# A two-layer graph network: six sets of gathered rows in layer 0 instead of four, leaky ReLU in place

### What does this kernel compute?

```python
def layer0(node_states, edges, kernel, kernel_attention):
    src, dst = edges[:, 0], edges[:, 1]
    h = node_states @ kernel
    logits = leaky_relu((concat([h[src], h[dst]], -1) @ kernel_attention)[:, 0], negative_slope=0.2)
    scores = exp(clip(logits, -2.0, 2.0))
    alpha = scores / segment_sum(scores, src)[src]
    return segment_sum(h[dst] * alpha[:, None], src)

def layer1(x, src, dst, edge_weight, edge_attr, ...):
    C = 0.5 * (cos(edge_weight * pi / CUTOFF) + 1.0)
    Wf = (tanh(edge_attr @ W_f1 + b_f1) @ W_f2 + b_f2) * C[:, None]
    agg = segment_sum((x @ W_in)[src] * Wf, dst)
    return tanh(agg @ W_out + b_out) @ W_lin + b_lin

x = layernorm(x + layer0(x, (src, dst), ...))
x = layernorm(x + layer1(x, ...))
```

### What does the change do?

`SLOTS` goes from 4 to 6, for the gathered rows and for the windows of source terms. To make room in SBUF, the leaky ReLU overwrites its input `z` (the tile `bent` is gone), and `w_in` is loaded into the tile of `kT`, which has been read by then. The add of ScalarE for set n, which writes `z`, now waits for the exponential of set n - 2 instead of its leaky ReLU. More slots need more semaphores, so four pairs of semaphores in each of the two general paths for graphs that fit no window (`attend_any`, `convolve_any`, not executed with these inputs) become single ones.

```diff
-SLOTS = 4
+SLOTS = 6
...
-        w_in_sb = one("w_in_sb", [P, D])
...
-        work = one("work", [P, 8, UNIT * WIN0])
+        work = one("work", [P, 6, UNIT * WIN0])
...
-        ones = one("ones", [P, P])
+        ones, w_in_sb = one("ones", [P, P]), kT
...
-        z, bent, grown, mask = (... for k in range(4))
+        z, grown, mask = (... for k in range(3))
...
                 dve.wait_ge(z_ready, n + 1)
-                reached(dve, grown_ready, n - 1)
-                nc.vector.scalar_tensor_tensor(out=bent[q], in0=z[q], scalar=0.2, in1=z[q], op0=ALU.mult,
+                nc.vector.scalar_tensor_tensor(out=z[q], in0=z[q], scalar=0.2, in1=z[q], op0=ALU.mult,
                                                op1=ALU.max).then_inc(bent_ready, 1)
...
                 act.wait_ge(uw_in[j], 16 * (n // SLOTS + 1))
-                reached(act, bent_ready, n - 1)
+                reached(act, grown_ready, n - 1)
...
-                nc.scalar.activation(grown[q], bent[q], ACT.Exp, bias=c["minus_two"][:, 0:1]).then_inc(grown_ready, 1)
+                nc.scalar.activation(grown[q], z[q], ACT.Exp, bias=c["minus_two"][:, 0:1]).then_inc(grown_ready, 1)
```

More of the change, by code:

```diff
@@ L266, in attend @@
         u_out = shares_uw[0:1, 0:NB * P]
-        z, bent, grown, mask = ([work[:, 2 * k + q, :].rearrange("p (t x) -> p t x", t=UNIT) for q in range(2)] for k in range(4))
+        z, grown, mask = ([work[:, 2 * k + q, :].rearrange("p (t x) -> p t x", t=UNIT) for q in range(2)] for k in range(3))
         rows_flat, work_flat = rows_all[:].rearrange("p j t x -> p (j t x)"), work[:].rearrange("p k x -> p (k x)")
@@ L911, in attend_any @@
         ids_in = sem("ids_in")
-        ids_ready, halves_ready, keys_ready, equal_ready = (sems(n) for n in ("ids_ready", "halves_ready", "keys_ready", "equal_ready"))
+        ids_ready, halves_ready, keys_ready, equal_ready = (sem(n) for n in ("ids_ready", "halves_ready", "keys_ready", "equal_ready"))
         gathered, clipped, scored, weighted, summed, sums_ready = (
@@ L929, in _ @@
                 for q in range(2):
-                    gate(pool, c, ids_ready[q], it + 1)
+                    gate(pool, c, ids_ready, it * 2 + q + 1)
                     gate(pool, c, weighted[q], it)
@@ L957, in _ @@
                     nc.vector.tensor_copy(dst_i[q][:], dst_all[:, cols])
-                    nc.vector.tensor_copy(src_i[q][:], src_all[:, cols]).then_inc(ids_ready[q], 1)
+                    nc.vector.tensor_copy(src_i[q][:], src_all[:, cols]).then_inc(ids_ready, 1)
                     nc.vector.tensor_copy(src_f[q][:], src_all[:, cols])
@@ L963, in _ @@
                     nc.vector.tensor_copy(hl[q][:, 0, :], hi_i[q][:])
-                    nc.vector.tensor_copy(hl[q][:, 1, :], lo_i[q][:]).then_inc(halves_ready[q], 1)
+                    nc.vector.tensor_copy(hl[q][:, 1, :], lo_i[q][:]).then_inc(halves_ready, 1)
                 for q in range(2):
-                    dve.wait_ge(keys_ready[q], it + 1)
+                    dve.wait_ge(keys_ready, it * 2 + q + 1)
                     dve.wait_ge(summed[q], it)
@@ L971, in _ @@
                             op0=ALU.is_equal, op1=ALU.mult, accum_out=cnt[q][:, u:u + 1])
-                    last.then_inc(equal_ready[q], 1)
+                    last.then_inc(equal_ready, 1)
                     own.inc(nc.vector.tensor_scalar(away[q][:], src_f[q][:], c["spare_row"][:, 0:1], None, ALU.subtract))
                     own.wait(dve)
-                    dve.wait_ge(equal_ready[q], it + 1)
+                    dve.wait_ge(equal_ready, it * 2 + q + 1)
                     own.inc(nc.vector.scalar_tensor_tensor(out=z[q][:], in0=cnt[q][:], scalar=1.0, in1=away[q][:],
@@ L996, in _ @@
                 for q in range(2):
-                    pe.wait_ge(halves_ready[q], it + 1)
-                    pe.wait_ge(equal_ready[1 - q], it + q)
+                    pe.wait_ge(halves_ready, it * 2 + q + 1)
+                    pe.wait_ge(equal_ready, it * 2 + q)
                     for u in range(TS):
@@ L1003, in _ @@
                                                 start=False, stop=True)
-                    last.then_inc(keys_ready[q], 1)
-                    pe.wait_ge(equal_ready[q], it + 1)
+                    last.then_inc(keys_ready, 1)
+                    pe.wait_ge(equal_ready, it * 2 + q + 1)
                     pe.wait_ge(weighted[q], it + 1)
@@ L1428, in convolve_any @@
         ids_in, weights_in, cut_ready, ones_ready = sem("ids_in"), sem("weights_in"), sem("cut_ready"), sem("ones_ready")
-        ids_ready, halves_ready, keys_ready, equal_ready, attr_in = (
-            sems(n) for n in ("ids_ready", "halves_ready", "keys_ready", "equal_ready", "attr_in"))
+        ids_ready, halves_ready, keys_ready, equal_ready = (
+            sem(n) for n in ("ids_ready", "halves_ready", "keys_ready", "equal_ready"))
+        attr_in = sems("attr_in")
         gathered, hid_done, hid_ready, filtered, msg_ready, summed, sums_ready = (
```

### Where does the old version spend its time?

The page is one execution under the profiler, slowest core; times in us unless marked ns, Lnnn a source line. Parts: engine busy times, 40 slices in busy tenths (PEclk is TensorE's granted clock), DMA queues, the critical chain, the costliest instruction groups (busy, mean ns, idle before and its releaser), DMA issues. The chain is left out here.

```text
span 8883.9 us, 118001 instructions
## 1 busy us (share of the span) xinstructions
PE 6433.8 (72%) x32272; PEld 5425.0 (61%) x32272; DVE 3670.6 (41%) x10458; ACT 2013.1 (23%) x5246; POOL 6398.1 (72%) x6503
## 2 busy tenths in 40 slices
PE   3567676676666667777776778877778777788776
PEld 1466666666666666666765556655656565566564
DVE  8554444544355444333333333333333333333334
ACT  1222222222222223333331111111111111111112
POOL 1677777777777777766765777777777777777774
PEclk7555555555555555555557888888888888888887
DMA  3232233323223223233332222222222222222223
GB/s 90 46 58 59 59 59 57 59 59 58 59 57 59 58 59 61 65 71 74 73 69 72 79 79 79 78 79 79 79 78 79 78 80 78 79 78 79 78 80 94
DMA packets 463591, 624.36 MB, mean 70 GB/s; under 512 B 229122, under 2 KB 305544, under 8 KB 462742
## 3 DMA queue, kind: packets, MB, share of 16 engines
q0 software_dynamic: 206848, 429.00, 21.1%
q1 hardware_dynamic: 218074, 172.14, 8.0%
q10 hardware_dynamic: 38332, 19.47, 0.8%
HBM read 594.22 MB, written 25.90 MB: 70 GB/s over the span
## 5 line engine op out<-in xcount | busy, mean ns | idle before, releaser
L396 POOL DMA_INDIRECT at_rows_all<-hv,dst_i x3232 | 3284.3, 1016 | 1352.6 <-issue 897.6
L1272 POOL DMA_INDIRECT co_h_src<-h,co_src_i x3232 | 3059.0, 946 | 1044.5 <-issue 950.7
L719 PE MATMUL at_ps_agg<-at_shares_uw,at_rows_all 128*128 128x80 f32 x6464 | 1570.6, 423 | 1307.2 <-DVE at_shares_uw L514 1306.7
L719 PEld LDWEIGHTS at_ps_agg<-at_shares_uw,at_rows_all 128*128 128x128 f32 x6464 | 1411.3, 322 | 1463.7 <-DVE at_shares_uw L514 1448.9
L1328 DVE TENSOR_TENSOR co_msg<-co_ps_f,co_h_src 128x512 f32<-128x512 f32 x808 | 558.7, 691 | 2652.6 <-issue 1511.7
L822 ACT ACTIVATE at_work<-at_shares_uw,at_rows_all 128x80 f32<-128x80 f32 x3232 | 902.6, 350 | 3151.1 <-DMA at_rows_all<-hv,dst_i 2898.0
L1377 PE MATMUL co_ps_agg<-co_share,co_msg 128*128 128x64 f32 x6464 | 972.2, 299 | 859.9 <-DVE co_msg L1328 859.3
L721 PE MATMUL at_ps_agg<-at_shares_uw,at_ones 128*128 128x80 f32 x6464 | 1499.5, 411 | 0.0
L1377 PEld LDWEIGHTS co_ps_agg<-co_share,co_msg 128*128 128x128 f32 x6464 | 884.2, 212 | 968.0 <-DVE co_msg L1328 564.2
L1362 PEld LDWEIGHTS co_ps_f<-co_w_sb,co_hid 128*128 128x128 f32 x6464 | 1190.3, 230 | 423.4 <-issue 361.5
L721 PEld LDWEIGHTS at_ps_agg<-at_shares_uw,at_ones 128*128 128x128 f32 x6464 | 1429.0, 323 | 0.0
(11 more groups left out here) (149 smaller groups left out, 2416.2 us busy)
## 6 DMA issues: line engine op xcount, KB each, us to landing
co_at<-in_attr SPq DMA_DIRECT2D x404, 256.0 KB
at_rows_all<-hv,dst_i POOLq DMA_INDIRECT x3232
co_h_src<-h,co_src_i POOLq DMA_INDIRECT x3232
at_shares_uw<-u_d SPq DMA_DIRECT2D x808, 40.0 KB, 2.9
hv<-at_work ACTq DMA_DIRECT2D x14, 458.5 KB, 5.6
at_rows_all<-in_xT SPq DMA_DIRECT2D x14, 448.0 KB, 4.6
at_keys<-in_x SPq DMA_DIRECT2D x14, 448.0 KB, 3.8
x<-at_sign_row ACTq DMA_DIRECT2D x14, 448.0 KB, 3.1
```

The costliest lines, as they stand in the source:

```text
L396: pool.indirect_dma_start(rows[j][:, t, :], None, hv[:, :], bass.IndirectOffsetOnAxis(e["dst_i"][:, n * UNIT + t:n * UNIT + t + 1], 0)).th ...
L719: nc.tensor.matmul(ps_agg[:, q, 0, 0:WIN0], rows[j][:, t, 0:D], share[q][:, t, :], start=t == 0, stop=t == UNIT - 1)
L1272: pool.indirect_dma_start(h_src[q][:, t, :], None, h1[:, :], bass.IndirectOffsetOnAxis(src_i[q][:, t:t + 1], 0)).then_inc(gathered[2 * q + ...
```

### What were the times without the change?

| what | before |
|---|---|
| median of 3 runs | 8886.43 us (8884.58 to 8888.67) |
| the profiled execution, time / span | 8885.63 us / 8883.9 us |
| layer 0's gathers, L396, first and last start | 268.0 us, 4662.8 us |
| GpSimd busy | 6398.1 us, 72% |
| TensorE busy | 6433.8 us, 72% |
| VectorE busy / ScalarE busy | 3670.6 us, 41% / 2013.1 us, 23% |

### What happened to the run time?

Run time went down by 1.2%.

| what | before | after |
|---|---|---|
| median | 8887.55 us (4 runs, 8884.58 to 8894.36) | 8781.25 us (4 runs, 8778.96 to 8789.81) |
| ratio to before | | 0.9881, 95% interval 0.9866 to 0.9896 |
| the profiled execution, time / span | 8885.63 / 8883.9 us | 8789.81 / 8788.1 us |
| layer 0's gathers, first and last start | 268.0, 4662.8 us | 268.2, 4563.5 us |
| layer 1's gathers, first and last start | 4723.7, 8766.3 us | 4624.4, 8668.7 us |

A forecast was written before the change was run, and what follows sets the result against it. GpSimd's issue of gathers was taken to bound layer 0, with layer 1 unchanged; 85% of 112 us of last-quarter waits, less 3 us of backlog, gave about 92 us gained: 8794 us, range 8766 to 8845.

The forecast's parts named there:

- The cause: Layer 0's last quarter: SyncE's wait for the h1 store delays u windows; ScalarE stands 7.67 us, GpSimd loses 6.66 us.
- The ceiling, from GpSimd's waits: Layer 0: waits for TensorE, 213.9 us in 314 cases, leave 120 us without 0.3 us gaps; 112 us in the last quarter.
- the size that was taken: Layer 0's last quarter: 85% of 112 us of waits, less 3 us of backlog, gives a gain of about 92 us.
- 3 us of backlog at the end: End of layer 0: TensorE's backlog left to drain, 3 us taken off the gain.
- TensorE's catching up: Between updates: 14.3 sets at 3.4 us, 12 us update work and a stall near 8 us make 69 against GpSimd's 71.5 us.
- 10 us of look-ahead against 8 us an update: Last quarter: six sets put GpSimd two sets, 10 us, further ahead, more than the mean loss of 8 us an update.
- The in-place ReLU costs nothing: Layer 0, ScalarE: its next pair waits for its own Exp, just finished when it matters, on an idle engine; costs nothing.
- The way to the other side: Deeper gathers and u loads crowd: 20 ns on each of 3232 gathers adds 65 us, 40 us gain left, 8911 us; slower 0.04.

### Why was the prediction right, and which of its steps were off?

**The cause.** The main cause of the 106 us is that two more sets of gathered rows keep GpSimd, whose issue of gathers sets layer 0's pace, from waiting for TensorE during the 14 node updates of layer 0's last quarter. Its true waits for TensorE there (those beyond the 0.3 us gap that every gather has) fell from 111.7 to 2.2 us, and the last gather starts 99 us earlier, while the first three quarters kept their times. With the slot count alone put back to four, the kernel took 0.9997 of the time before; with five sets, 0.9926; with six, 0.9881; with six sets of rows and four windows of source terms, 0.9888.

**The ceiling, from GpSimd's waits.** The prediction took the waits for TensorE, less the 0.3 us gap, as all that more buffers can remove: 120 us, 112 of them in the last quarter. That held: 109.5 us of the 112 went. GpSimd's ordinary gaps were left out rightly; its busy time was not, as told below. The Trainium skill ("Perfetto Trace Analysis", Optimization Strategy) says that a gap that repeats on the engine that should be saturated can mean too little SBUF for the next tile. The trace agrees: gaps such as the 6.66 us before a gather, released by TensorE's sum of the set that held the slot, were gone with more slots. The 0.3 us gap is of another kind: it still stands before every gather, and no slot removes it.

**The step that missed: the size that was taken.** The prediction counted 85% of 112 us less 3 us of backlog at the end, 92 us, because TensorE's catching up looked tight (69 us of work against 71.5 us between updates). Measured were 106 us. The discount was not needed: 98% of the waits went, and the drain at the end did not grow, 60.9 us from the last gather of layer 0 to the first of layer 1 in both kernels. TensorE did catch up between updates; the 15% were put on it with no row behind them. What did take from the gain was a term that the sum put at nothing: GpSimd's busy time rose by 25.2 us, and of 124.5 us less idle time 99.3 us were left in the profiled pair. So the sum took off 20 us of waits and backlog that did not stay, and nothing for 25 us of longer gathers (1016 ns each before, 1024 ns after). That the two nearly offset each other is luck, and the time lay inside the range.

**The cause was told too simply.** The prediction laid the whole loss on SyncE's wait for the store of the node rows updated last (h1), with the windows of source terms behind it. Taking that wait off the windows in the kernel with four sets, by moving SyncE's load of x four sets later, won 65 us and left 50.8 us of GpSimd's waits. So a little over half of the waits, 61 of 112 us, came from SyncE's. Of what is left 46.7 us stand right behind TensorE's own part of the update, seven transposes and seven small products in one block of 6.6 us ahead of a set whose shares are ready. The kernel before shows both waits at one update, the 6.66 us before the gather at 3716.41 us and then:

```profile
3715.21 0.31 PEld L744 LDWEIGHTS at_ps_sort<-ident,acc 128*128 128x128 f32 x1
...
3726.30 0.95 POOL L396 DMA_INDIRECT at_rows_all<-hv,dst_i  x1 [5.19 <-PE at_ps_agg L721]
```

TensorE's block runs from 3715.21 us to the weight load at 3721.80 us, and the gather at 3726.30 us waits 5.19 us for the sum behind it. The prediction had 12 us of update work in its sum for TensorE's pace, but not in its account of the lag. That the block is the cause of these waits is read from the traces; no run moved it. The ceiling did not depend on whose fault the lag was, so the time came out all the same.

**10 us of look-ahead against 8 us an update.** This compared a margin with a mean, and a mean hides larger lags: in the kernel before, the two waits of one update came to 6.7 + 4.9 = 11.6 us above the gaps at the largest (gathers at 4209.8 and 4219.7 us). Five sets show how it works out: 5 us more look-ahead left 53.4 us of waits, 3.8 us an update, where 8 - 5 would leave 3. With six sets 2.2 us remain, so the margin is little more than just enough.

**The in-place ReLU costs nothing.** Held with four sets: with everything of the change but the slots the ratio was 0.9997 (0.9987 to 1.0007). With six sets ScalarE's exponential waits 66.3 us for VectorE's ReLU, which it did not before; no run put the separate tile back beside six sets, but GpSimd has only 2.2 us of waits left in the last quarter.

**The way to the other side.** The prediction feared gathers 20 ns longer each, by crowding, and a lost gain; together 8911 us. The gain was not lost, but gathers did grow, in the last quarter. Over its 808 gathers (from the 2425th on) the mean was 974 ns in the kernel before and 965 and 971 ns in two other kernels with four sets; it was 991 ns with five sets, 997 ns in the kernel after and 990 ns with six sets of rows and four windows. With six sets and the load of x later it was 978 ns. Between before and after that is 18.6 of the 25.2 us that GpSimd's busy time rose. In the three quarters with the sort the means overlap, 1026 to 1030 ns with four sets and 1025 to 1033 ns with five or six, so depth alone does not lengthen a gather. What the traces show instead is that gathers above 1.1 us end with VectorE's instructions (last section), and that the last quarter has 40 to 66 of them with four sets and 76 to 103 with five or six. It fits that a GpSimd that no longer waits issues more gathers while VectorE is at work; no run showed it by itself.

### What carries over to other kernels?

When one engine sets the pace, read its waits by releaser and by stretch, and subtract the gap that every instruction of the kind has: what is left is all that deeper buffering can give, and here it gave 98% of it. Compare the added look-ahead with the lag of a whole disturbance and not with its mean, and deepen only the buffer that the pacing engine fills: two more windows of source terms were worth nothing beside two more sets of rows. Before spending SBUF on depth, look at what each engine's order puts in front of the work of the steady loop: with four sets, moving one waiting load four places back gave 65 of the 106 us for no memory, and TensorE's block of update work ahead of a ready set is the next candidate.

### What did the runs show of the hardware that had not been expected?

A gather takes longer where VectorE works beside it. In layer 1 a gather took 946 ns in the mean; in layer 0 it took 2509.7 us / 2439 = 1029 ns in the three quarters with the sort and 774.6 us / 795 = 974 ns in the last one. The longest of the kernel before, in its timeline:

```profile
3602.33 3.52 DVE L574 TENSOR_TENSOR out_f<-out_f,at_keys 128x3232 f32<-128x3232 int32 x1
...
3602.98 3.68 POOL L396 DMA_INDIRECT at_rows_all<-hv,dst_i  x1 [0.30 <-issue]
```

The gather began while VectorE's long operation on two SBUF inputs ran, and ended 3606.66 - 3605.85 = 0.81 us after it. It is no single case: of the 652 gathers of layer 0 that took more than 1.1 us, 647 ended 0.81 to 0.83 us after some VectorE instruction had ended, and of the 2360 that took less than 0.96 us only 60 did. It looks as if such a gather does nearly all its work only after VectorE is done. The Trainium skill ("SBUF — State Buffer", SBUF: two separate sides) describes the port pair that VectorE and GpSimd share as an exclusive lock, which a VectorE operation with two SBUF inputs also takes against a GpSimd one that reads SBUF. The row fits this, if a gather counts as one that reads SBUF, which no run here shows; no run took VectorE's work away either, so the lock is not shown as the cause. Over the sort quarters the excess over 946 ns comes to about 2439 x 83 ns = 200 us, an estimate. That is twice what this change gained, and it lies on GpSimd, the engine that sets the pace.
